# Attention scores and products on 64-row tiles in two PSUM banks, masked key eviction, and projections split by pairs

**Profiler page.** One profiled execution on the slowest core, in us unless ns is written; L12 is line 12 of the kernel. 1 busy time (PEld: TensorE's weight loads), 2 busy tenths in 40 slices (PEclk: granted clock), 3 DMA queues, 4 the chain that ended last, 5 costly groups with the idle time before them and its releaser, 6 DMA issues.

```text
span 8429.9 us, 339120 instructions
## 1 busy us (share of the span) xinstructions
PE 8090.8 (96%) x135808; PEld 5583.3 (66%) x135808; DVE 5670.8 (67%) x10961; ACT 5815.7 (69%) x11649; POOL 4357.9 (52%) x5449
## 2 busy tenths in 40 slices
PE   7999999999999999999999999999999999999999
PEld 4666666666666666666666666666666666666666
DVE  5666666666666666666666666666666666666666
ACT  5676676676666766676666676676666766767666
POOL 7554555545555555455554455555545555455550
PEclk9999999999999999999999999999999999999999
DMA  3222222222222222222222222222222222222222
GB/s 77 61 65 62 63 67 62 65 65 62 66 63 63 66 62 66 64 63 66 62 65 64 62 67 62 63 66 62 66 64 62 66 63 65 64 62 67 61 63 52
DMA packets 411009, 538.89 MB, mean 64 GB/s; under 512 B 155241, under 2 KB 159798, under 8 KB 409654
## 3 DMA queue, kind: packets, MB, share of 16 engines
q1 hardware_dynamic: 303286, 409.64, 17.8%
q0 software_dynamic: 106496, 109.26, 7.4%
HBM read 115.58 MB, written 0.07 MB: 14 GB/s over the span
## 4 chain that ended last, share of the span: by engine, by line
PE 94%; issue 3%; POOL 2%; ACT 0%; DMA 0%; POOLq 0%; DVE 0%; SPq 0%
PE v_ps L352 20%; PE s_ps L431 15%; PE q_ps L339 15%; PE o_ps L443 13%; PE o_ps L362 13%; PE d_ps L381 8%; PE f_ps L405 3%; PE t_ps L315 3%; POOL rows L291 2%; PE d_ps L384 1%; PE f_ps L396 1%; PE k_ps L341 1%; POOL x_dnn L272 0%; PE f_ps L416 0%; ACT x L502 0%
## 5 line engine op out<-in xcount | busy, mean ns | idle before, releaser
L291 POOL DMA_INDIRECT rows<-in_table,idx_now x3328 | 3166.6, 951 | 3309.6 <-PE t_ps L315 2393.8
L573 DVE TENSOR_REDUCE row_max<-s_ps 128x16 f32<-128x416 f32 x1536 | 908.1, 591 | 2453.5 <-PE s_ps L431 2404.2
L471 ACT ACTIVATE k_bd<-k_ps 32x416 f32<-32x416 f32 x4608 | 2341.8, 508 | 53.6
L352 PEld LDWEIGHTS v_ps<-w_att,x 128*128 128x128 f32 x12288 | 1542.3, 196 | 1113.1 <-issue 1113.1
L352 PE MATMUL v_ps<-w_att,x 128*128 128x128 f32 x12288 | 1859.5, 295 | 59.0 <-issue 59.0
L339 PE MATMUL q_ps<-x,w_qk 64*64 64x416 f32 x6144 | 1461.2, 549 | 210.5 <-issue 210.2
L272 POOL COPY x_dnn<-x 64x208 f32<-64x208 f32 x2048 | 1171.7, 572 | 613.3 <-POOL x_dnn L272 397.2
L431 PEld LDWEIGHTS s_ps<-k_bd,q_sb 128*32 128x32 f32 x49152 | 1103.9, 110 | 547.7 <-issue 526.5
L431 PE MATMUL s_ps<-k_bd,q_sb 128*32 128x104 f32 x49152 | 1462.9, 258 | 0.0
L341 PE MATMUL k_ps<-x,w_qk 64*64 64x416 f32 x6144 | 1461.5, 549 | 0.0
L443 PE MATMUL o_ps<-pt_bd,v_sb 128*32 128x104 f32 x49152 | 1406.3, 253 | 0.0
(11 more groups left out here) (50 smaller groups left out, 5131.7 us busy)
## 6 DMA issues: line engine op xcount, KB each, us to landing
pt_bd<-pt_sb SPq DMA_DIRECT2D x6144, 64.0 KB
rows<-in_table,idx_now POOLq DMA_INDIRECT x3328
x_all<-in_xt SPq DMA_DIRECT2D x64, 39.0 KB
idx_all<-in_idx SPq DMA_DIRECT2D x1, 1664.0 KB, 7.4
w_emb<-in_w SPq DMA_DIRECT2D x2, 832.0 KB
out<-result SPq DMA_DIRECT2D x64, 1.0 KB
w_sb<-in_w SPq DMA_DIRECT2D x1, 128.0 KB
w_qk<-in_wq SPq DMA_DIRECT2D x2, 48.0 KB, 6.3
```

Source lines behind the costliest of these rows:

```text
L291: pool.indirect_dma_start(out=rows[:, g, halves[e]], out_offset=None, in_=table, in_offset=bass.IndirectOffsetOnAxis(ap=idx_now[:, at:at + ...
L352: last = pe.matmul(v_ps[:, g * PE_ROWS:(g + 1) * PE_ROWS], src[:, 4 * g:4 * g + 4, :], w_att[:, l, 0, :], start=True, stop=True)
L471: last = act.activation(to, keys, ACT.Copy)
```

**Timings so far.**

| measure | value |
|---|---|
| time before, median of 3 | 8444.18 us (8441.5 to 8449.73) |
| the profiled execution's own time | 8431.77 us |
| its span | 8429.9 us |
| TensorE matmul (PE) busy | 8090.8 us, 96% |
| TensorE weight load (PEld) busy | 5583.3 us, 66% |
| VectorE (DVE) busy | 5670.8 us, 67% |
| ScalarE (ACT) busy | 5815.7 us, 69% |
| GpSimd (POOL) busy | 4357.9 us, 52% |
| mean granted TensorE clock | 0.97 |

**Reference program.**

```python
def _interacting_layer(att, wq, wk, wv, wres):
    q = _split_heads(jnp.einsum('bfe,eo->bfo', att, wq))
    k = _split_heads(jnp.einsum('bfe,eo->bfo', att, wk))
    v = _split_heads(jnp.einsum('bfe,eo->bfo', att, wv))
    scores = jnp.einsum('hbik,hbjk->hbij', q, k)
    attn = jax.nn.softmax(scores, axis=-1)
    out = jnp.einsum('hbij,hbjd->hbid', attn, v)
    ...
    out = out + jnp.einsum('bfe,eo->bfo', att, wres)
    return jax.nn.relu(out)
...
logit = jax.nn.relu(X @ lin_W + lin_b)
emb = emb_tables[jnp.arange(N_SPARSE), sparse_idx]
att = emb
for l in range(L):
    att = _interacting_layer(att, Wq[l], Wk[l], Wv[l], Wres[l])
...
h = jax.nn.relu(dnn_in @ dnn_W1 + dnn_b1)
h = jax.nn.relu(h @ dnn_W2 + dnn_b2)
stack = jnp.concatenate([att_flat, h], axis=-1)
return jax.nn.sigmoid(logit + stack @ out_W)
```

**Patch.** Queries and keys each go, for 8 pairs, to one of two banks of `qk_ps` by 64x64 tiles; the second side has the two examples of a pair exchanged in the output partitions. In each half of 64 partitions the keys then belong to one example, so the operand of a score matmul needs two blocks (heads) and not four. ScalarE evicts keys with two 128-partition operations that multiply by a mask of ones and zeros, in place of three 32-partition operations and one on VectorE. A score matmul takes 64 rows, 32 columns and 52 moving columns, and so does a product matmul; there are 32 of each in a unit. The residual projection takes four 64x64 matmuls of 208 columns in place of one of 128x128 with 416. The embedding transposes use a bank of `qk_ps`; the bank of the small network's tail is dropped, and the tail uses the network's bank, one slot later. `x_end` is laid out with fields outside pairs, so the output weights read contiguous columns. GpSimd copies for the small network are made for two chunks at once.

```diff
-        x_end = sb("x_end", [PE_ROWS, PAIRS, FIELDS])
+        x_end = sb("x_end", [PE_ROWS, FIELDS, PAIRS])
...
-        k_bd = [sb(f"k_bd{i}", [PE_ROWS, BLOCKS, COLS]) for i in range(2)]
+        k_bd = [sb(f"k_bd{i}", [PE_ROWS, HEADS, COLS]) for i in range(2)]
...
-        pt_bd = [sb(f"pt_bd{i}", [PE_ROWS, 4, QUADS * BLOCKS, FP]) for i in range(BDSLOTS)]
+        pt_bd = [sb(f"pt_bd{i}", [PE_ROWS, 2, QUADS * BLOCKS, FP]) for i in range(BDSLOTS)]
+        head_mask = sb("head_mask", [PE_ROWS, HEADS])
...
-        q_ps, k_ps, v_ps, s_ps, o_ps, t_ps, d_ps, f_ps = (
-            bank(n) for n in ("q_ps", "k_ps", "v_ps", "s_ps", "o_ps", "t_ps", "d_ps", "f_ps"))
+        v_ps, d_ps = (bank(n) for n in ("v_ps", "d_ps"))
+        qk_ps, s_ps, o_ps = (ctx.enter_context(nc.psum_tensor(n, [PE_ROWS, 2, 512], fp32)) for n in ("qk_ps", "s_ps", "o_ps"))
+        t_ps = qk_ps[:, 0, :]
...
+        def side(pairs, r):
+
+            return pairs.rearrange("p (g r a) f -> p g r a f", g=QUADS, r=2)[:, :, r, :, 0:FIELDS]
...
                         part = slice(FP * a, FP * a + FP)
-                        sp.dma_start(pt_bd[u % BDSLOTS][part, a, :, :], pt_sb[u % 2][part, :, :]).then_inc(landed, 16)
+                        sp.dma_start(pt_bd[u % BDSLOTS][part, a % 2, :, :], pt_sb[u % 2][part, :, :]).then_inc(landed, 16)
...
-                for c in range(CHUNKS):
-                    wait(pool, x0_ready, it * CHUNKS + (c + 1))
+                for c in range(0, CHUNKS, 2):
+                    wait(pool, x0_ready, it * CHUNKS + (c + 2))
                     pool.sem_inc(cleared, 1)
                     for e in range(2):
-                        twins = x0[halves[e], c, :, 0:FIELDS].rearrange("p n (i t) -> p t i n", t=2)
+                        twins = x0[halves[e], c:c + 2, :, 0:FIELDS].rearrange("p c n (i t) -> p t i (c n)", t=2)
                         for t in range(2):
-                            pool.tensor_copy(x_dnn[halves[t], :, e, c, :], twins[:, t, :, :]).then_inc(x_dnn_ready, 1)
-                            pool.wait_ge(x_dnn_ready, it * CHUNKS * 4 + (4 * c + 2 * e + t + 1))
+                            pool.tensor_copy(x_dnn[halves[t], :, e, c:c + 2, :].rearrange("p i c n -> p i (c n)"),
+                                             twins[:, t, :, :]).then_inc(x_dnn_ready, 1)
+                            pool.wait_ge(x_dnn_ready, it * CHUNKS * 2 + (2 * c + 2 * e + t + 1))
...
-            def embed(it, c):
-
+            def embed(it, c, evicted):
+
+                wait(pe, qk_ready, evicted)
...
                     wait(pe, qk_ready, n)
-                    wait(pe, k_rest_ready, n)
+                    for i, c0 in embedded(it, s - 1):
+                        wait(pe, x0_ready, i * CHUNKS + (c0 + 1))
                     pe.sem_inc(pe_cleared, 1)
-                    src = source(l, c)
-                    for e in range(2):
-                        pe.matmul(q_ps[halves[e], 0:COLS], w_qk[halves[e], l, 0:EMB], src[halves[e], :, 0:FIELDS],
-                                  start=True, stop=True)
-                        last = pe.matmul(k_ps[halves[e], 0:COLS], w_qk[halves[1 - e], l, EMB:], src[halves[1 - e], :, 0:FIELDS],
-                                         start=True, stop=True)
+                    for kind in range(2):
+                        for r in range(2):
+                            for e in range(2):
+                                rows_of = halves[e ^ r]
+                                to = qk_ps[halves[e], r, kind * SIDE:(kind + 1) * SIDE]
+                                last = pe.matmul(to.rearrange("p (g a f) -> p g a f", g=QUADS, a=2), w_qkr[rows_of, l, kind, :],
+                                                 side(source(l, c)[rows_of, :, :], r), start=True, stop=True)
                     last.then_inc(qk_done, 1)
+
+
+                u, n, there = unit(it, s)
+                if there:
+                    l, c = divmod(u, CHUNKS)
+                    wait(pe, x_ready, n)
+                    pe.sem_inc(pe_cleared, 1)
+                    for r in range(2):
+                        for e in range(2):
+                            rows_of = halves[e ^ r]
+                            pe.matmul(o_ps[halves[e], r, 0:SIDE].rearrange("p (g a f) -> p g a f", g=QUADS, a=2),
+                                      w_qkr[rows_of, l, 2, :], side(source(l, c)[rows_of, :, :], r),
+                                      start=True, stop=False, skip_group_check=True)
...
-                u, n, there = unit(it, s)
-                if there:
-                    l, c = divmod(u, CHUNKS)
-                    wait(pe, x_ready, n)
-                    pe.matmul(o_ps[:, 0:COLS], w_att[:, l, 1, :], source(l, c)[:, :, 0:FIELDS], start=True, stop=False,
-                              skip_group_check=True)
...
                     for f in range(FIELDS):
                         j = f % 4
-                        last = pe.matmul(f_ps[FP * j:FP * j + FP, EXAMPLES:EXAMPLES + PAIRS], ow_att_sb[:, f, :], x_end[:, :, f],
+                        last = pe.matmul(d_ps[FP * j:FP * j + FP, EXAMPLES:EXAMPLES + PAIRS], ow_att_sb[:, f, :], x_end[:, f, :],
...
-                    embed(i, c)
+                    embed(i, c, unit(it, s + PROJ)[1] + 1)
...
                     wait(pe, qk_ready, n + 1)
-                    wait(pe, k_rest_ready, n + 1)
                     wait(pe, sub_done, n)
-                    for p in range(CHUNK):
-                        g, a = divmod(p, 4)
-                        last = pe.matmul(s_ps[FP * a:FP * a + FP, g * QCOLS:(g + 1) * QCOLS],
-                                         q_sb[u % 2][:, p * FIELDS:p * FIELDS + FP],
-                                         k_bd[u % 2][:, :, p * FIELDS:(p + 1) * FIELDS], start=True, stop=True)
+                    pe.sem_inc(pe_cleared, 1)
+                    for g in range(QUADS):
+                        for a in range(4):
+                            at = (a // 2 * CHUNK // 2 + 2 * g + a % 2) * FIELDS
+                            for half in range(2):
+                                last = pe.matmul(s_ps[FP * a:FP * a + FP, half, 2 * g * FIELDS:2 * (g + 1) * FIELDS],
+                                                 q_sb[u % 2][halves[half], at:at + FP],
+                                                 k_bd[u % 2][halves[half], :, at:at + FIELDS], start=True, stop=True)
                     last.then_inc(s_done, 1)
...
                     wait(pe, *moved(it, s))
+                    pe.sem_inc(pe_cleared, 1)
                     for g in range(QUADS):
                         for b in range(BLOCKS):
-                            last = pe.matmul(o_ps[FP * b:FP * b + FP, g * QCOLS:(g + 1) * QCOLS],
-                                             v_sb[u % VSLOTS][:, g, HD * b:HD * b + HD],
-                                             pt_bd[u % BDSLOTS][:, :, g * BLOCKS + b, 0:FIELDS], start=False, stop=True,
-                                             skip_group_check=True)
+                            for r in range(2):
+                                of, h = b ^ (HEADS * r), b % HEADS
+                                m = (b // HEADS * QUADS + g) * HEADS + h
+                                last = pe.matmul(o_ps[FP * b:FP * b + FP, r, 2 * g * FIELDS:2 * (g + 1) * FIELDS],
+                                                 v_sb[u % VSLOTS][halves[r], g, HD * of:HD * of + HD],
+                                                 pt_bd[u % BDSLOTS][halves[r], :, m, 0:FIELDS],
+                                                 start=False, stop=True, skip_group_check=True)
                     last.then_inc(o_done, 1)
...
-                    act.activation(q_sb[u % 2][:, 0:COLS], q_ps[:, 0:COLS], ACT.Copy)
-                    for b in range(3):
-                        to, keys = key_block(u, b)
-                        last = act.activation(to, keys, ACT.Copy)
+                    act.activation(q_sb[u % 2][:, 0:COLS].rearrange("p (r n) -> p r n", r=2), qk_ps[:, :, 0:SIDE], ACT.Copy)
+                    for h in range(HEADS):
+                        last = act.activation(k_bd[u % 2][:, h, :].rearrange("p (r n) -> p r n", r=2), qk_ps[:, :, SIDE:COLS],
+                                              ACT.Copy, scale=head_mask[:, h:h + 1])
                     last.then_inc(qk_ready, 1)
...
+                for i, c in embedded(it, s):
+                    wait(act, xt_done, i * CHUNKS + (c + 1))
+                    wait(act, x_dnn_ready, (i * CHUNKS + (c // 2 * 2 + 2 - CHUNKS)) * 2)
+                    first = c * COLS % PE_ROWS
+                    act.activation(x0[:, c, :, 0:FIELDS], t_ps[:, first:first + COLS].rearrange("p (n f) -> p n f", f=FIELDS),
+                                   ACT.Copy).then_inc(x0_ready, 1)
...
-                        to = x_end[:, c * CHUNK:(c + 1) * CHUNK, :]
-                    act.activation(to, o_ps[:, 0:COLS].rearrange("p (n f) -> p n f", f=FIELDS), ACT.Relu).then_inc(x_ready, 1)
```

(95 more changed lines are left out.)

1 line of the change is left out of this document (removed).

**Effect.** The kernel now needs 14.6% more time.

The changed kernel takes 9678.99 us (9672.19 to 9700.34) beside 8446.95 us for the kernel before: a ratio of 1.146, 95% interval 1.144 to 1.148. It is slower by 1232 us, where 1214 us less were forecast.

What follows compares the result with a forecast made beforehand. TensorE was taken to bound the kernel, busy 8090.8 of 8429.9 us. From 8444 us, 1137 (residual, scores, product) and 128 (output weights) came off and 51 (transposes' wait) was added: 7230 us, range 6650 to 7800.

Steps and rivals of the forecast that it cites:

- more instructions: Words in the forecast's sum, named against the savings beside the wait of the embedding transposes, with no separate price.
- the 51 us: Embedding transposes wait for the query and key eviction sharing their bank: perhaps 0.1 us for each of 512.
- The mis-sized term: Scores and product stages: 0.60 us each with eight concurrent tiles, from 0.85 and 0.81, saving 0.25 and 0.21 us.
- The slower case: Scores and product: weight loads of both row halves serial, 64 at 22.5 ns, 1.44 us a stage; about 9760 us; slower 0.11.
- The residual: Residual stage of each unit: two steps of four 64x64 tiles take 0.42 us, from 0.70, saving 0.28 us.
- The output weights: Output weights, once per iteration: contiguous columns save 2 us of over 3.27 us, 128 us over 64 iterations.

Runs made afterwards that it cites:

- run 799: Not a run label: 799 is us of idle time. The run meant: changed kernel with 16 score and 16 product matmuls of 104 columns a unit; 7682.9 us.

**Why the prediction was wrong.**

The forecast was 7230 us, 1214 us less than before; measured were 1232 us more. In the span of the profile the forecast missed by 2468 us: 1345 us of busy TensorE that it took off and that stayed, and 1123 us of idle TensorE that it did not have. By these sums either miss by itself would have left the time within 2% of before. Two steps failed, and both come from the number of matmuls: one cost was left at nothing, and one term was mis-sized.

**The main cause of the slower kernel: the change nearly doubles TensorE's instructions, and they don't arrive fast enough.** The forecast named "more instructions" but gave them no price; the 51 us beside the words are for a wait of the embedding transposes. Matmul records rose from 135,808 to 255,744, each with a weight load. The trace shows instructions brought in transfers of 16.4 KB, and TensorE standing still after 256 of them, in the middle of a stage and for up to 2.6 us, until some 1.3 to 1.6 us after the next transfer had finished. Idle TensorE went from 339 to 1513 us, 94% of the longer span, and of the added 1174 us the waits that nothing in the profile releases are 912 us, some 770 of them inside stages and the others at the turns of the loop. Most of the rest, 222 us, is TensorE waiting for ScalarE's evictions. Two runs bear it out. With the same number of instructions and four times the columns in each matmul of the two stages, 1782 us more work, the kernel took only 866 us longer than the changed one, because idle TensorE fell to 592 us. With 16 matmuls of 104 columns in place of 32 of 52 in each of the two stages, on the same tiles and banks, it took 7682.9 us, 1996 us less (both runs multiplied other blocks than asked). In the second run 799 us of idle and 1204 us of busy time went.

**The mis-sized term: scores and product.** The forecast took 0.60 us for each stage, a saving of 0.46 us a unit or about 700 us. Scores took 0.75 us (0.85 before), and their busy time fell by 81 us, from 1462.9 to 1381.6. The product took 0.65 to 0.91 us in the units read without a stop in it. Its 0.81 us before, from which the forecast counted, came from an unusual unit; in seven of eight units it was 0.71. Its busy time rose by 228 us, from 1406.3 to 1634.0; by the trace's clock records 48 of the 1634 us stood at the lower clock, so the clock explains little of it. So the term that was to save 700 us cost 146. Half the columns would have halved a stage only if columns alone bounded it. The scores on 64x32 tiles show the price of a record, busy time by count: 14.1 ns at 52 columns, 19.3 at 104 (the run with half the matmuls), 26.3 at 208 (the run with four times the columns). Half the columns took a quarter off a record, and there were twice as many. The Trainium skill, page "TensorEngine Tiling (Array Packing)", section "Instruction Overhead", warns against taking a tiling factor from a dimension that is already small; the 14.1 ns at 52 columns against 19.3 at 104 agree with it.

**The slower case was named for another reason.** The forecast gave 0.11 to loads of the two row halves going one after the other, at 1.44 us a stage, and 9760 us, near the 9679 us measured. But the stages took 0.75 and 0.65 to 0.91 us where no stop fell into them, and halving the columns of the product's loads took 36 us from that stage. The near number is luck, since the mechanism is a wrong one; its chance should have been an allowance for twice the instructions in any form.

**What held.** The residual on four 64x64 tiles fell from 0.70 to 0.49 us in the unit read, near the 0.42 forecast, and from 1372.8 to 1039.4 us of busy time: 333 us where 430 were forecast. The output weights, now on contiguous columns, fell from 241.4 to 111.1 us: 130 us where 128 were forecast. The embedding transposes wait 39 us for the key eviction that shares their bank, where 51 were forecast. Not in the sum was the other side of the new layout: the last layer's eviction writes with a stride and takes 895 in place of 517 ns, and the residual waits 93 us for it in all.

**What the stops cost besides.** After a stop of 1.7 us TensorE got 0.57 of the full clock in the stretch read. By the mean granted clock of 0.950 (0.970 before), 968 us of the span stood at the lower level, after 506 before. At half speed that is some 230 us of lost work, an estimate. With the value products moved to between scores and product, and every instruction kept, the kernel took 9459 us, with a clock of 0.968 and 1278 us idle. So the crowding of small matmuls in two neighbouring stages makes a part of the loss, and the mean rate of instructions most of it.

**What stays open.** How much of a small matmul's time is its load and how much its dispatch was not separated. How long a block of 256 instructions takes to come can be read from the trace of the changed kernel. In 359 cases one stop followed another a block later. The next transfer then started 1.1 to 4.4 us after TensorE went on (2.6 in the mean), took 1.2 us, and TensorE went on 1.4 us after its end: 5.2 us in the mean, from 3.5 to 6.7. Only the start varies much. In the time by which transfers started later than 1.1 us, 5.9 data packets were under way in the mean, against 3.6 over the whole span. So the kernel's own DMA traffic may hold its instructions up; no run tests that. With 4.8 and 5.0 us of work per 256 instructions (the kernel before with its matmuls cut in two, and the run with four times the columns) there were next to no stops inside stages, and with 4.1 us there were some 770 us of them.

**What to carry to other kernels.**

Before cutting matmuls into smaller tiles, count TensorE's instructions (loads and matmuls) per unit of time beside the streamed columns: here 256 of them in 4.8 us of work ran through, and 256 in 4.1 us did not. A finer tile paid here where each matmul kept many columns: the residual's have 208, and the run with half the matmuls, with 104 columns in each score and product matmul, took 0.912 of the time before. When "issue" (time in which nothing that the profile shows held the engine) grows in the chain of waits and the stops lie a fixed number of instructions apart, another order of the stages helps little (2.1% here, by putting the value products between scores and product): make fewer, longer instructions.

**What the runs showed of the hardware that was not expected.**

- Instructions come to TensorE in blocks of 256, and it can outrun them: 1513 us of idle time at 511,488 loads and matmuls in 9684 us, 592 us at the same number in 10544 us. From one such stop to the next, a block later, it took 3.5 to 6.7 us.
- Cutting 104 columns into two matmuls of 52 on 128x32 tiles cost 8% with next to no added stops: scores took 17.0 ns of busy time a record, after 29.8 with 104 columns. On 64x32 tiles it was 14.1 ns at 52 columns and 19.3 at 104.
- Stops of 0.8 and 1.7 us were followed by a stretch with 0.57 of the full clock, in which the query and key products took 1.59 in place of 0.86 us.
- A ScalarE eviction of 128x416 with a strided write took 895 in place of 517 ns, and TensorE matmuls of 128 columns fell from a mean of 439 to 276 ns when their moving columns became contiguous.
